# Attention of 16 heads written out without a loop, with one comparison moved behind two maxima

## The edit

The loop over heads is replaced by 16 copies of its body on all engines. In each unit the comparison (`spread`) moves from ahead of the low part of qp to behind the first two maxima, and the top-k steps are shared out anew. The store of the first index block is issued earlier in the preparing stage. At the start of the attention SyncE waits for the rotation tables before it loads the second block of tokens.

```diff
@@ preparing stage, SyncE
             sp.dma_start(head0["raw_c"], a["wc"][0]).then_inc(s_small, 16)
+            sp.dma_start(flat_indices(a["idxh"][0]), idx0h[:, :]).then_inc(s_fout, 16)
...
-            sp.dma_start(flat_indices(a["idxh"][0]), idx0h[:, :]).then_inc(s_fout, 16)
@@ attention
-        SHARES = ((0, 6), (6, 7), (7, 10)), ((10, 16), (16, 17), (17, 20)), \
-                 ((20, 26), (26, 27), (27, 30)), ((30, 36), (36, 37), (37, 2 * ROUNDS + 3))
+        SHARES = ((0, 6), (6, 8), (8, 9)), ((9, 17), (17, 19), (19, 20)), \
+                 ((20, 28), (28, 30), (30, 31)), ((31, 38), (38, 40), (40, 2 * ROUNDS + 3))
 
         def loop(eng, body):
-            body(0)
-            with eng.Fori(1, HEADS - 1) as i:
-                body(i)
-            body(HEADS - 1)
+            for h in range(HEADS):
+                body(h)
@@ attention, SyncE
             replicate(0, 0)
+            sp.wait_ge(s["rot_in"], 16)
             tokens(1, 1)
@@ attention, VectorE
                     background(h, SHARES[b][0])
-                    if not last:
-                        spread(u + 1)
                     if b == 1:
                         low_w2(h)
                     low_part(qp, ps_q, "qp", u)
                     background(h, SHARES[b][1])
                     maxes(u, b, (0, 1))
+                    if not last:
+                        spread(u + 1)
                     background(h, SHARES[b][2])
```

## The computation

```python
x = x + tanh(g_xattn[0]) * attention(layernorm(x), ctx)      # 16 heads, 4 batches: the stage that is changed
x = x + tanh(g_ffn[0])   * ffn(layernorm(x), lut[gate_idx], lut[up_idx], lut[down_idx])
x = x + tanh(g_xattn[1]) * affinity(ctx, layernorm(x))       # top 153 of 512 in each row are kept
x = x + tanh(g_ffn[1])   * moe(layernorm(x))                 # 64 experts, 8 for each token

def attention(hidden, kv):                                   # B=4, S=L=512, H=16
    q = rope(einsum('bshk,hkq->bshq', (hidden @ Wq.T).reshape(B, S, H, 128), w_kc_q))
    kv = rope(kv)
    s = einsum('bhsr,bhlr->bhsl', einsum('bshq,hqr->bhsr', q, W_qr), einsum('bld,hdr->bhlr', kv, W_kr))
    c = einsum('bhsl,bld->bhsd', softmax(s), kv)
    return einsum('bhsd,hkd->bhsk', c, w_kc_kv).transpose(0, 2, 1, 3).reshape(B, S, -1) @ Wo.T
```

## Where the time went without the edit

| what | value |
|---|---|
| time, median of 3 runs | 2756.57 us |
| profiled execution, its time | 2754.48 us |
| its span | 2752.7 us |
| TensorE matmul busy | 2470.2 us, 90% |
| VectorE busy | 1997.4 us, 73% |
| GpSimd busy | 1583.1 us, 58% |
| ScalarE busy | 1358.1 us, 49% |
| granted TensorE clock, mean | 0.949 |

### One profiled run, no edit

One profiled execution on the slowest core, in us unless ns is written; L12 is line 12 of the kernel. 1 busy time (PEld: TensorE's weight loads), 2 busy tenths in 40 slices (PEclk: granted clock), 3 DMA queues, 4 the chain that ended last, 5 costly groups with the idle time before them and its releaser, 6 DMA issues. The chain is left out here.

```text
span 2752.7 us, 48596 instructions
## 1 busy us (share of the span) xinstructions
PE 2470.2 (90%) x14872; PEld 1932.7 (70%) x14872; DVE 1997.4 (73%) x3332; ACT 1358.1 (49%) x2571; POOL 1583.1 (58%) x1401
## 2 busy tenths in 40 slices
PE   5579898889888988898889989999965999999997
PEld 2356666666666666676667658877855999999996
DVE  4368787778777877787778844676666888888885
ACT  2335555555445554554455543333313666666664
POOL 0046666666666665665676654534413777777774
PEclk8789999999999999999999999999986999999999
DMA  9687676667666766676667540101015999999996
GB/s 284 257 215 185 166 170 176 169 167 167 176 169 166 168 176 168 163 171 176 168 166 169 143 171 1 47 0 46 24 39 196 266 271 266 269 268 268 265 270 118
DMA packets 188827, 476.19 MB, mean 173 GB/s; under 512 B 46736, under 2 KB 66576, under 8 KB 179472
## 3 DMA queue, kind: packets, MB, share of 16 engines
q1 hardware_dynamic: 117920, 383.34, 51.0%
q0 software_dynamic: 28672, 67.13, 11.2%
q10 hardware_dynamic: 42096, 24.25, 3.1%
HBM read 394.53 MB, written 80.08 MB: 172 GB/s over the span
## 5 line engine op out<-in xcount | busy, mean ns | idle before, releaser
L562 POOL TENSOR_TENSOR qrot<-prod 128x512 f32<-128x512 f32 x128 | 162.3, 1290 | 425.6 <-DVE prod L940 425.6
L665 ACT ACTIVATE attn<-ps_s,nmax 128x512 f32<-128x512 f32 x256 | 176.6, 690 | 339.3 <-DVE nmax L957 339.3
L1690 POOL DMA_INDIRECT out<-y_e,rows x128 | 229.9, 1796 | 90.8 <-DMA out<-y_e,rows 41.9
L600 POOL TENSOR_TENSOR qcut<-qrot,qcut 128x512 fp32r<-128x512 f32 x192 | 239.3, 1277 | 0.0
L868 PE MATMUL ps_t<-attnT,kv 128*128 128x512 f32 x512 | 238.3, 608 | 0.7 <-ACT attnT L674 0.7
L987 DVE MAX8 top<-left 128x8 f32<-128x512 f32 x304 | 210.1, 691 | 19.8
L957 DVE TENSOR_REDUCE nmax<-ps_s 128x1 f32<-128x512 f32 x256 | 176.2, 689 | 62.9 <-PE ps_s L123 56.3
L793 PE MATMUL ps_q<-xs,wq 128*128 128x512 f32 x768 | 199.8, 412 | 14.1 <-PEq L147 14.1
L615 POOL TENSOR_TENSOR x_sb<-prod,x_sb 128x512 f32<-128x512 f32 x128 | 162.3, 1288 | 68.4 <-ACT prod L692 68.4
L989 DVE MATCH_REPLACE8 left<-top,left 128x512 f32<-128x512 f32 x288 | 194.8, 676 | 0.0
L119 PE MATMUL ps_s<-kvT,qp 128*128 128x512 f32 x256 | 113.6, 444 | 89.1 <-DVE qp L1015 88.1
(11 more groups left out here) (247 smaller groups left out, 7649.5 us busy)
## 6 DMA issues: line engine op xcount, KB each, us to landing
xs<-via_xs SPq DMA_DIRECT2D x252, 512.0 KB, 6.3
idxr<-via_idxh SPq DMA_DIRECT2D x512, 132.0 KB, 5.3
raw_g<-in_w_gate SPq DMA_DIRECT2D x64, 512.0 KB, 6.2
raw_u<-in_w_up SPq DMA_DIRECT2D x64, 512.0 KB, 8.1
raw_d<-in_w_down SPq DMA_DIRECT2D x64, 512.0 KB, 5.8
idx<-in_idx SPq DMA_DIRECT2D x15, 528.0 KB, 10.4
via_lutgu<-w_gu ACTq DMA_DIRECT2D x16, 352.0 KB, 7.8
fold<-in_woT ACTq DMA_DIRECT2D x4, 1024.0 KB, 21.5
```

Of the source, the lines that this page charges most:

```text
L562: pool.tensor_tensor(qrot[:, t, :], prod[:, 2 * t, :], prod[:, 2 * t + 1, :], ALU.add)\
L600: pool.tensor_tensor(qcut[:, 1, t, :], qrot[:, t, :], qcut[:, 0, t, :], ALU.subtract)\
L665: act.activation(attn[:, j, :], ps_s[j % 2][:, :], ACT.Exp, bias=nmax[:, b % 2, j:j + 1], accum_out=esum[:, b % 2, j:j + 1]).then_inc(s["e ...
L1690: pool.indirect_dma_start(a["acc"][:, :], bass.IndirectOffsetOnAxis(ap=rows[:, qq, n:n + 1], axis=0), y[:, qq % 2, n, :], None, compute_op ...
```

## Timing with the edit

Change in run time: +0.88%.

The kernel after takes 2780.77 us (median of 4 runs, 2776.20 to 2786.36) against 2755.95 us before (4 runs): ratio 1.0088, 95% interval [1.0067, 1.0109]. It is slower by about 25 us, 0.9%, where 11 us less were forecast, and lies above the forecast range. The profiled execution is the highest of the four (2786.36 us, span 2784.4).

The account below looks back on a forecast made before the run. TensorE sets the attention's pace, about 20.6 us a unit, except at head seams. Seams at 105 against 114 us, plus some 2 us saved in preparation, gave about 11 us less: 2745 us, 8 times in 10 between 2692 and 2768.

Parts of the forecast that it names:

- Writing out the heads: At seams with a loop jump: removes 13 instruction waits, 108.1 us together; alone worth about 13 x 7.4 = 96 us.
- The new wait: At all 15 seams: affinity rows land 6 us later, so VectorE waits nearly 9 us for data in place of code.
- loads of one queue are served in order: SyncE's loads: if the queue serves in order, the rows' landing moves by the whole 6 us, from about 1064.3.
- the price of a seam: Between heads: about 7 us at all 15 after, against 8.6 us at 13 and 1.2 us at 2 before.
- the 8.6: Old seam with a jump: 8.6 us, from a loop head of 91.0 us against 82.4 for four units, lower clock included.
- The 7: New seam between heads: about 7 us, with VectorE waiting nearly 9 us and gaining back 1.3 us.
- The turning point: At the seams: rows landing 1 us later still make each of 15 cost 8.5 us, 2768 us; slower had chance 0.24.
- the good case: At the seams: landing stays near 9 us after issue, seams cost about 4 us, kernel near 2700 us.
- The earlier index store: In the preparation: issuing the index store earlier saves some 2 us.
- The wait for the rotation tables: The added table wait: claimed to move nothing.

## Review

### Why the prediction was wrong

A seam is the passage from one head to the next, a unit one batch of a head. The rows are the next head's affinity rows, 256 KB, which SyncE loads near the end of a head; VectorE's first top-k maximum of the new head waits for them. Shortly behind it VectorE makes the low part of qp, for which TensorE's scores wait. The start of this low part in the last unit of a head serves below as the zero of time at a seam.

**The main cause.** Moving the comparison behind the two maxima made the rows of the next head late, because their load stands behind the index and token loads in SyncE's program order, and these stand behind the comparison. VectorE waits for the rows before it can take up the new head, 156.8 us over 16 heads, and TensorE waits for VectorE. With nothing changed but the rows' load ahead of the other two, the kernel took 2659.81 us in place of 2780.77, and the wait fell to 1.0 us.

**Writing out the heads: right.** The forecast said that it ends 13 waits of 8.3 us for instructions and would alone be worth about 96 us. The waits went, and written out alone the kernel took 2652.62 us, 104 us less. The profile names nothing that ended these waits; that they are waits for code is read from their going with the loop. The Trainium skill, "Runtime: NRT & Kernel Launch", section "Instruction fetch mechanics", says that straight code is fetched ahead, and that a taken jump to code that isn't held makes the engine wait for a fetch. The trace agrees: 108.1 us of such waits with the loop, 0.3 us without.

**The new wait: right in kind, too short.** The forecast had the comparison end 6 us later, the rows be issued 3.3 us later and land 6 us later, and VectorE wait nearly 9 us at each of the 15 seams (from 1061.8 to 1070.3, that is 8.5). The wait came to 10.4 us on the mean ((156.8 - 1.2) / 15, the 1.2 us at head 0). The comparison ended 5.8 us behind the zero in place of 1.5 ahead of it, 7.2 us later; 1.1 us of this is its own length there, 2.40 us in place of 1.31. The rows were issued at 11.6 us (median) in place of 7.2, and landed 12.9 us after issue in place of 9.0. So they landed some 8 us later in place of 6.

What is ahead of the rows in the queue sets their landing, more than the moment of their issue. At four of the 15 seams they were issued latest, 12.7 to 13.25 us behind the zero; at one of these the issues ahead took 4.45 us for the index blocks and 2.81 us for the tokens, against 3.56 and 1.84 at most seams. Yet VectorE could take the rows up within 10.7 us of the issue at these four, and its waits there, 9.4 to 9.7 us, are the shortest. That loads of one queue are served in order was an assumption, and it held. The moved bytes of the kernel after, from 1062 to 1102 us, one figure per us:

```profile
GB/s 74 131 385 418 406 397 279 25 0 0 0 0 0 0 228 177 135 127 118 127 127 98 295 405 414 400 416 400 399 408 365 165 7 0 0 0 0 0 0 0
```

The replicated indices go at 118 to 135 GB/s from 1078 to 1083, and only then the tokens and the rows, with transfers of ScalarE's queue among them, at some 400 GB/s until 1093, when VectorE's wait ends. The packets of SyncE's queue come in that order: the 128 of the index blocks (8448 bytes each), then those of the tokens (4096 bytes), and the 128 of the rows (2048 bytes) only with the last of the tokens. The rows' landing after issue, 12.9 us at the median behind the other loads and 3.5 us ahead of them, says it again. The Trainium skill, "DMA: Bandwidth & Descriptors", section "Queues, rings and completion order", has it that each DMA engine takes descriptors in the order of their ring; the two medians agree.

**The step that failed: the price of a seam, on both sides of the sum.** The forecast set "15 x 7 = 105 against 13 x 8.6 + 2 x 1.2 = 114 us". Measured against four ordinary units (4 x 20.6 = 82.4 us), a seam with a jump cost 92.1 - 82.4 = 9.7 us: the 8.6 came from a mean over all 15 heads that had the two short ones in it. The new seam cost 93.3 - 82.4 = 10.9 us in place of 7. The 7 was the wait of 8.5 us less 1.3 us that VectorE gains, and two things were missing from it. The wait was 1.9 us longer: the next low part of qp came at 29.1 us on the mean, 8.5 us later than in an ordinary unit. And there was no term for TensorE's lower granted clock after the stall. At one seam, behind a stall of 6.86 us, it took 7.5 us from the first scores matmul to the end of the third block of scores (1098.33 to 1105.81), against 5.1 in the unit before (1070.17 to 1075.27); the new head's first unit took 22.7 us on the mean, 2.1 more than an ordinary one. These 8.5 and 2.1 us make up nearly all of the 10.9.

The seams with a jump had paid the same toll: the granted clock was 0.63 there and 0.62 here in the 6 to 7 us behind the stall, and the first unit took 22.7 us there as well. So the sum was 15 x 10.9 = 164 against 13 x 9.7 + 1.4 + 2.1 = 130 us, 34 us more; the starts of one VectorE operation that comes once in each head give 34.7 for these seams.

**The turning point was named.** The forecast said that the kernel ends slower if the rows land 1 us later still; they landed some 2 us later than it had reckoned. But it gave slower only 0.24, although every microsecond in the price of a seam counts 15 times, and its range reached 53 us down, to the good case, and only 23 us up.

**The small edits.** The earlier index store was to save 2 us in the preparation; the attention's first matmul starts at 137.47 in place of 136.63 us, so the traces show no such gain. The wait for the rotation tables moved nothing: VectorE waits 8.5 us in all for the first replicated indices before and after.

### What to carry to other kernels

Ahead of moving an operation on an engine with room, list which transfers its end sets free and what stands behind them in the same queue: here an operation that ended 7.2 us later pushed a load that had nothing to do with it out of its slack. A wait that disappears is worth only what lies between it and the next wait on the same instruction: writing out the heads gave 104 us with the rows late by under 3 us, and 37 us with them late by over 10. And where a price is paid at every seam, read it from seams of one kind, as a mean over two kinds priced the old seams at 8.6 us in place of 9.7, and give a new stall the same toll of the lower clock that the old one shows.

### What had not been expected of the hardware

The comparison that was moved took 1.31 us in most of its old places and up to 2.41 us in its new ones, 1.69 us on the mean over 64 (107.9 us in all, against 84.8 before). The 31 slow ones are those of a head's second and last batch, and each of them overlaps GpSimd's instructions for 1.7 us or more. In the last batch it now runs beside GpSimd's additions, and GpSimd's sum of lookup parts took 1.70 us there in place of 0.68. GpSimd in the kernel after:

```profile
1071.35 2.72 POOL L614 TENSOR_TENSOR x_sb<-prod,x_sb 128x512 f32<-128x512 f32 x2
1074.03 1.70 POOL L581 TENSOR_TENSOR lsum<-lparts 128x264 f32<-128x264 bf16 x1
```

The Trainium skill, "SBUF — State Buffer", section "Who interferes with whom", says that VectorE in its two-port modes and GpSimd share a pair of ports and that one of them waits for the whole of the other's instruction. The lengthened instructions on both engines are in line with it; no run here took GpSimd's work away to show that it is the cause.
